# A new order of the attention stages: next rows turned ahead of the sums, second norm behind the maxima, ranks and scatter an iteration later

### Which function is being tuned?

```python
h = concat([cls, patches @ W + b, txt], axis=1)          # (16, 165, 256)
x = layernorm(h)
Q, K, V = split(x @ W_qkv.T); Q, K = rope(Q), rope(K)
h = h + softmax(causal(Q @ K.T / 4)) @ V @ W_o.T
x2 = layernorm(h)
gate_vals, idx = top_k(x2 @ router_w, 2); gates = softmax(gate_vals)
for each row and each of its two experts e:
    out = gelu(x2 @ w1[e] + b1[e]) @ w2[e] + b2[e]
    y += gate * (layernorm(x2 + out) * gamma[e] + beta[e])
h = h + y
```

### Which lines change?

Each engine's list is reordered. TensorE turns the rows of image b+1 in iteration b, ahead of the sums of image b-2; the second norm's turned rows and the logits of image b-3 go behind the sums and the values; the ranks of an image are made in the iteration after its logits, from bank A6 (the logits stay in A7), and slots and scatter follow an iteration later too. GpSimd now begins with the rotation, then the first norm of the next image, the scatter, the low halves, all six selects, the second norm and the tail select. ScalarE and VectorE follow suit, both weight conversions of an iteration serve the same block, and the pipeline has one iteration more.

```diff
@@ banks @@
+        LG, RK = (bank[:, 0:2 * E].rearrange("p (a e) -> p a e", a=2) for bank in (A7, A6))
...
@@ rounds @@
 
-            for b in range(3):
+            for b in range(5):
                 one(b, b % 2)
-            with eng.Fori(0, (NB - 4) // 2) as g:
-                one(g * 2 + 3, 1)
-                one(g * 2 + 4, 0)
-            for b in range(NB - 1, NB + 3):
+            with eng.Fori(0, (NB - 6) // 2) as g:
+                one(g * 2 + 5, 1)
+                one(g * 2 + 6, 0)
+            for b in range(NB - 1, NB + 4):
                 one(b, b % 2)
 
         CONSTS = [(ident, "ident"), (ident_b, "ident_b"), (mask_m, "mask_m"), (mask_t, "mask_t"),
...
@@ -281,32 +283,30 @@
             load_rows(H, 0, s["h_in"])
             for par in range(2):
                 sp.dma_start(KA[6:71:64, par, :, 0:S], a["ones_row"]).then_inc(s["rows_in"], 16)
-            load_w1(0)
 
             def one(b, par):
-                if there(b) and there(b - 1):
-                    await_(sp, "w1lo", b)
-                    load_w1(b)
                 if there(b + 1):
                     await_(sp, "xn_ok", b + 1)
                     load_rows(H, b + 1, s["h_in"])
-                if there(b - 1):
-                    await_(sp, "w2lo", b - 1)
-                    load_w2(b - 1)
+                if there(b):
+                    await_(sp, "w1lo", b)
+                    load_w1(b)
+                    await_(sp, "w2lo", b)
+                    load_w2(b)
+                if there(b - 4):
+                    store_h2(b - 4)
                 if there(b - 3):
-                    store_h2(b - 3)
+
+                    normed, stored = b - 3, 32 * (b - 3)
+                    if not isinstance(b, int):
+                        normed, stored = sp.to_reg(normed), sp.to_reg(stored)
+                    await_(sp, "x2_ok", normed)
+                    await_(sp, "h2_out", stored)
+                    load_rows(HR, b - 3, s["hr_in"])
                 if there(b):
                     spread(b, par)
                 if there(b - 1):
                     move_maxima(b - 1, 1 - par)
-                if there(b - 2):
-
-                    normed, stored = b - 2, 32 * (b - 2)
-                    if not isinstance(b, int):
-                        normed, stored = sp.to_reg(normed), sp.to_reg(stored)
-                    await_(sp, "x2_ok", normed)
-                    await_(sp, "h2_out", stored)
-                    load_rows(HR, b - 2, s["hr_in"])
 
             rounds(sp, one)
             sp.wait_ge(s["h2_out"], 32 * NB)
...
@@ -396,25 +397,23 @@
             rsqrt(mv1, rs1, nm1, nb1, "1", 0)
 
             def one(b, par):
-                if there(b - 2):
-                    select(b - 2, range(2))
                 if there(b):
                     rope(b)
-                if there(b - 2):
-                    select(b - 2, range(2, 4))
-                if there(b - 3):
-                    rsqrt(mv2, rs2, nm2, nb2, "2", b - 3)
+                if there(b + 1) and there(b):
+                    rsqrt(mv1, rs1, nm1, nb1, "1", b + 1)
+                if there(b - 4):
+                    scatter(b - 4)
                 if there(b):
                     lows(b)
                 if there(b - 2):
+                    select(b - 2, range(4))
                     select(b - 2, range(4, 6))
-                if there(b + 1) and there(b):
-                    rsqrt(mv1, rs1, nm1, nb1, "1", b + 1)
+                if there(b - 3):
+                    rsqrt(mv2, rs2, nm2, nb2, "2", b - 3)
                 if there(b - 2):
                     select_tail(b - 2)
                 if there(b - 3):
                     gates(b - 3)
-                    scatter(b - 3)
 
             rounds(pool, one)
             pool.wait_ge(s["scattered"], 64 * NB)
...
@@ -502,37 +501,35 @@
                 nc.scalar.activation(ed[:, :, :], df[:, :, :], ACT.Exp).then_inc(s["ed_ok"], 1)
 
             def one(b, par):
-                if there(b):
-                    x_high(b, par)
                 if there(b - 3):
                     o_high(b - 3)
                 if there(b - 2):
                     exps(b - 2, 0)
+                if there(b):
+                    highs(b)
                 if there(b - 1):
                     v_copy(b - 1, 1 - par)
+                if there(b + 1) and there(b):
+                    xn_apply(b + 1)
                 if there(b - 2):
                     exps(b - 2, 1)
+                    exps(b - 2, 2)
+                    exps(b - 2, 3)
                 if there(b):
-                    highs(b)
-                if there(b - 2):
-                    exps(b - 2, 2)
+                    w_high(b, 0)
+                if there(b + 1) and there(b):
+                    x_high(b + 1, 1 - par)
                 if there(b - 3):
                     x2_apply(b - 3)
-                if there(b - 2):
-                    exps(b - 2, 3)
+                if there(b):
+                    w_high(b, 1)
                 if there(b - 3):
                     x2_turned(b - 3)
                     x2_copy(b - 3)
-                if there(b - 1):
-                    w_high(b - 1, 1)
-                if there(b + 1) and there(b):
-                    xn_apply(b + 1)
-                if there(b - 3):
                     gate_exp(b - 3)
-                if there(b):
-                    w_high(b, 0)
 
             xn_apply(0)
+            x_high(0, 0)
 
             rounds(act, one)
 
...
@@ -636,10 +633,10 @@
             def choose(b, link):
                 wait_apart(dve, s["lg_ps"], b + 1, s["cleared"])
                 for half in range(2):
-                    ins = nc.vector.max(m8[:, half, :], A7[:, half * E:(half + 1) * E])
+                    ins = nc.vector.max(m8[:, half, :], LG[:, half, :])
                 link(ins, alone=True)
                 for half in range(2):
-                    ins = nc.vector.max_index(i8[:, half, :], m8[:, half, :], A7[:, half * E:(half + 1) * E])
+                    ins = nc.vector.max_index(i8[:, half, :], m8[:, half, :], LG[:, half, :])
                 link(ins)
                 nc.vector.tensor_tensor(df[:, :, :], m8[:, :, 1:2], m8[:, :, 0:1], ALU.subtract).then_inc(s["df_ok"], 1)
 
@@ -652,47 +649,48 @@
 
             def place(b, link):
                 dve.wait_ge(s["rk_ps"], b + 1)
-                ranked = A7[:, 32:32 + 2 * E].rearrange("p (a c e) -> p a c e", a=2, c=1).to_broadcast([P, 2, 2, E])
+                ranked = RK[:, :, :].rearrange("p a (c e) -> p a c e", c=1).to_broadcast([P, 2, 2, E])
                 nc.vector.tensor_tensor(prod[:, :, :, :], onehot[:, :, :, :], ranked, ALU.mult)
                 link(nc.vector.tensor_tensor(run[:, :], run[:, :], cnt[:, 0, :], ALU.add))
                 nc.vector.tensor_reduce(slotf[:, :, :], prod[:, :, :, :], AX.X, ALU.add)
                 link(nc.vector.tensor_tensor(run[:, :], run[:, :], cnt[:, 1, :], ALU.add))
+                await_(dve, "scattered", 64 * b)
                 nc.vector.tensor_copy(slotu[:, :, :], slotf[:, :, :]).then_inc(s["slot_ok"], 1)
 
             norm1_stats(0)
+            x_low(0, 0)
 
             def one(b, par):
-                link = Chain(dve, s["route_step"], (b - 3) * RS, s["cleared"])
-                if there(b):
-                    x_low(b, par)
+                link = Chain(dve, s["place_step"], (b - 4) * 2, s["cleared"])
+                link2 = Chain(dve, s["route_step"], (b - 3) * RS, s["cleared"])
                 if there(b - 3):
                     o_low(b - 3)
+                if there(b):
+                    rotate(b)
+                if there(b - 4):
+                    place(b - 4, link)
+                if there(b + 1) and there(b):
+                    norm1_stats(b + 1)
                 if there(b - 1):
                     maxima(b - 1, 0)
-                if there(b):
-                    rotate(b)
-                if there(b - 1):
                     maxima(b - 1, 1)
-                if there(b - 3):
-                    residual(b - 3, link)
-                if there(b - 1):
                     maxima(b - 1, 2)
                     maxima(b - 1, 3)
+                if there(b - 3):
+                    residual(b - 3, link2)
+                if there(b):
+                    w_low(b, 0)
+                if there(b - 1):
                     maxima_turned(b - 1, 1 - par)
                 if there(b + 1) and there(b):
-                    norm1_stats(b + 1)
-                if there(b - 3):
-                    choose(b - 3, link)
-                if there(b - 1):
-                    w_low(b - 1, 1)
+                    x_low(b + 1, 1 - par)
+                if there(b):
+                    w_low(b, 1)
                 if there(b - 2):
                     o_sums(b - 2)
                     o_norm(b - 2)
                 if there(b - 3):
-                    place(b - 3, link)
-                    assert link.n == RS, link.n
-                if there(b):
```

(44 more changed lines are left out.)

### Where does the old version spend its time?

One profiled execution on the slowest core, in us unless ns is written; L12 is line 12 of the kernel. 1 busy time (PEld: TensorE's weight loads), 2 busy tenths in 40 slices (PEclk: granted clock), 3 DMA queues, 4 the chain that ended last, 5 costly groups with the idle time before them and its releaser, 6 DMA issues. The chain is left out here.

```text
span 805.4 us, 22294 instructions
## 1 busy us (share of the span) xinstructions
PE 602.0 (75%) x7096; PEld 483.1 (60%) x7097; DVE 469.5 (58%) x1207; ACT 341.8 (42%) x734; POOL 439.4 (55%) x576
## 2 busy tenths in 40 slices
PE   6335787777787877786774300999999999999991
PEld 4223565555665555564553200889989889988771
DVE  1136777667776676775662312368666667665752
ACT  1014445444344444434433100656555556555550
POOL 4024466666666676736655330056666666666663
PEclk9667877878877787876876655899999999999996
DMA  6233332333332243331321019112323322223211
GB/s 204 73 86 88 97 99 71 110 112 109 109 110 83 80 113 109 109 106 44 105 70 36 26 48 314 28 37 47 53 39 52 52 48 42 37 41 48 41 22 20
DMA packets 77133, 62.84 MB, mean 78 GB/s; under 512 B 38949, under 2 KB 72182, under 8 KB 76694
## 3 DMA queue, kind: packets, MB, share of 16 engines
q1 hardware_dynamic: 59862, 44.00, 19.6%
q0 software_dynamic: 14224, 11.95, 9.3%
q10 hardware_dynamic: 2992, 6.17, 2.3%
HBM read 36.28 MB, written 17.54 MB: 67 GB/s over the span
## 5 line engine op out<-in xcount | busy, mean ns | idle before, releaser
L1078 PE MATMUL HP<-xh,W1H 128*128 128x256 f16 (+1 forms) x464 | 119.9, 260 | 1.6 <-issue 0.8
L1079 PE MATMUL HP<-xl,W1H 128*128 128x256 f16 (+1 forms) x464 | 118.8, 258 | 0.0
L1080 PE MATMUL HP<-xh,W1L 128*128 128x256 f16 (+1 forms) x464 | 118.8, 258 | 0.0
L392 POOL DMA_INDIRECT slots<-XR,slotu x64 | 79.3, 1239 | 67.3 <-DVE slotu L660 46.7
L1093 PE MATMUL OP<-W2H,hh 128*128 x392 | 106.8, 273 | 0.2
L1095 PE MATMUL OP<-W2H,hl 128*128 x392 | 106.8, 273 | 0.0
L1094 PE MATMUL OP<-W2L,hh 128*128 x392 | 106.8, 273 | 0.0
L1137 ACT ACTIVATE hf<-HP,b1s 128x256 f32<-128x256 f32 (+1 forms) x232 | 88.3, 431 | 22.9 <-PE HP L1080 22.9
L1318 POOL TENSOR_TENSOR xb<-X,b2s 128x512 f32<-128x512 f32 (+1 forms) x29 | 30.1, 1040 | 122.4 <-DVE r L1248 97.8
L1240 DVE TENSOR_TENSOR hl<-hf,hh 128x512 f16<-128x512 f32 (+1 forms) x116 | 74.2, 648 | 28.4 <-ACT hh L1147 28.2
L1330 POOL DMA_INDIRECT out<-y,du x49 | 81.3, 1659 | 13.9 <-issue 11.6
(11 more groups left out here) (196 smaller groups left out, 1564.3 us busy)
## 6 DMA issues: line engine op xcount, KB each, us to landing
stg<-in_w SPq DMA_DIRECT2D x32, 512.0 KB, 4.9
X<-slots SPq DMA_DIRECT2D x20, 258.0 KB, 2.7
QA<-qkh SPq DMA_DIRECT2D x64, 41.2 KB
KA<-qkh SPq DMA_DIRECT2D x64, 41.2 KB
out<-HR SPq DMA_DIRECT2D x16, 128.0 KB
W2L<-in_patch_t SPq DMA_DIRECT2D x6, 288.0 KB, 8.4
H<-in_txt SPq DMA_DIRECT2D x16, 91.0 KB
HR<-in_txt SPq DMA_DIRECT2D x16, 91.0 KB
```

What stands on the lines that cost most here:

```text
L392: nc.gpsimd.indirect_dma_start(out=a["slots"], out_offset=bass.IndirectOffsetOnAxis(ap=slotu[0:n, half, c:c + 1], axis=0), in_=XR[0:n, hal ...
L1078: mm(out, wh, xh[:, par, k, 0:n], start=(k == 0), stop=False)
L1079: mm(out, wh, xl[:, par, k, 0:n], start=False, stop=False)
L1080: ins = mm(out, wl, xh[:, par, k, 0:n], start=False, stop=(k == KD - 1))
```

### What were the times without the change?

| what | value |
| --- | --- |
| median of 3 runs | 811.07 us |
| the profiled execution's own time | 807.35 us |
| its span | 805.4 us |
| mean granted TensorE clock | 0.831 of full speed |
| busy, share of span: TensorE / weight load / VectorE / ScalarE / GpSimd | 75% / 60% / 58% / 42% / 55% |
| first scatters of two successive images | 209.65 and 234.10 us |
| last scatter of the attention stage | 470.08 us |

### What happened to the run time?

New time over old: 1.0496, so slower.

The changed kernel takes 851.98 us (median of 4 runs, 851.41 to 852.82) against 811.71 us before (4 runs, 810.54 to 813.04): a ratio of 1.0496, 95% interval 1.0475 to 1.0517. It is 40 us slower. The profiled execution took 852.45 us with a span of 850.8 us and a mean granted TensorE clock of 0.809, against 807.35, 805.4 and 0.831; so the two traces lie 45 us apart, 5 us more than the medians.

The account below looks back on a forecast made before the run. It took a loop through GpSimd's line and TensorE as the bound: 4.4 + 0.5 + 15.1 + 5.2 = 25.2 us per iteration against 24.4, 10 us over twelve full iterations. Likeliest 816 us, range 800 to 831 us.

Parts of the forecast that it names:

- GpSimd's line: GpSimd from rope to tail select: 16.3 us of work per iteration, less 2.1 us gates, with 0.9 us between scatters, about 15.1 us.
- TensorE's small waits: TensorE's waits for the normed rows and the low halves, 3.2 us per iteration, which the change takes away.
- GpSimd's wait for slots: GpSimd waits 3.0 us per iteration for the slots; the change takes this away, as ranks and slots belong to an earlier iteration.
- its first wait: First norm's statistics, after the slots on VectorE, ahead of GpSimd's line: about half a microsecond more per iteration.
- three gaps between scatters: Time between the four scatters on GpSimd, 0.9 us, counted in the line of about 15.1 us.
- The way back: Sums' end, turned rows, values, logits until next query projection, 5.2 us, then query projection and rotation, 4.4 us.
- The end: First four iterations scatter nothing and may win a few microseconds; the extra last iteration gives some back; neither sized.
- The counter-case: TensorE keeps its higher clock; projection, values, logits take 2 us less; loop closes in 23.2 us, 797 us; faster: 0.28.

### Why was the prediction right in direction and wrong in size?

The prediction was slower, likeliest 816 us in a range of 800 to 831 us; the kernel took 851.98 us. It added an iteration up to 25.2 us, 0.8 us over the 24.4 us that it read before; measured are 27.3 us, 3.5 us over 23.85. What failed is the size of its largest term, GpSimd's line.

**The mechanism held.** The prediction said that the change takes away TensorE's small waits and GpSimd's wait for slots, but puts nearly all of GpSimd's work into one line between the rotated queries and the sums. That is what the trace shows. Before, the scatter also stood in a loop, ahead of the second norm that TensorE waited for; but the low halves, the first norm and the last selects came behind that norm in GpSimd's list and so, by the lists, off that way. After, the loop is: rotation, 18.0 us of GpSimd from its last step (rope) to the tail select with the scatter in the middle, the end of the sums, turned rows, values, logits, the next projection and rotation, 9.3 us. That makes 27.3 us per iteration against 23.85 us, and TensorE, busy 18.5 us in both, stands 4.5 us ahead of the sums.

**The main cause is the place of the scatter in that line.** With the scatter and its gates behind the tail select and nothing waiting for its landing, an iteration took 25.4 us instead of 27.3, and the kernel 832.39 us instead of 851.98: 19.6 us, half of the loss. TensorE kept its new order. A kernel with the same extra buffers and copies, but the scatter where the change put it, took 27.4 us per iteration and 863.16 us; of the 30.8 us to it about 10 lie in the last iterations, where its scatter waits for the copies, and say little of the place. Part of the gain may be the end of the collision between VectorE and GpSimd told of below, which went with the scatter: at most 0.9 us per iteration, not tested apart. The other half of the loss stays open: that kernel is still 2.4% over the one before, and its line then waits for the second norm's statistics on VectorE, which waits 1.5 us per iteration for the residual's rows from DRAM.

**The iteration before was taken too long.** The prediction read 24.4 us from one pair of scatters. But the iterations before are 23.25 and 24.45 us by turns, and it had taken a long one; over eight the mean is 23.85 us. Half a microsecond of the increase was lost there, 6 us over eleven iterations.

**The line was mis-sized: 15.6 us forecast with its first wait, 18.0 measured.** The forecast was GpSimd's busy time less the gates, plus three gaps between scatters, plus half a microsecond. Three things are in no busy time of before. The first norm waits 1.2 us for its statistics, not 0.5. The first scatter starts 0.7 us after the norm; before, it stood in the wait for slots, where no such delay can be seen (behind the tail select it starts after 0.2 us). And the six selects take 3.64 us instead of 2.77, because VectorE's conversion of the low half of W1, a weight block, now runs beside them; where it doesn't, with the scatter moved, they take 2.77 again. Together that is 2.3 us per iteration (0.7, 0.7 and 0.9), 25 us over the eleven: the largest part of the miss.

**The way back was about right.** 9.6 us were forecast for what TensorE and VectorE do between the tail select and the next rope, 9.3 measured. TensorE's work of the way back runs at a granted clock of 0.78, and the logits take 1.06 us instead of 1.9.

**The end was not sized.** From the rope of image 15 to the last scatter the change took 90.1 us instead of 83.4. The prediction counted on a few microseconds won in the first four iterations and some given back by the extra one, without a figure for either; the gain was 5.4 us by the rope of image 3, but only 0.8 us at the next one, and the end cost 6.7 us.

**The counter-case did not come.** It had TensorE, rid of its small waits, keep its higher clock and the iteration close in 23.2 us. The granted clock over whole iterations fell from 0.79 to 0.75.

**Shortening the line by a little gave nothing.** With the first norm's statistics made ahead of the slots on VectorE, the line to the tail select was 1.2 us shorter and the time the same, 851.8 us: TensorE was granted 0.59 and 0.73 by turns instead of 0.78 on the way back, and worked 0.8 us longer per iteration. With zeros written for W1's low half the line was 0.5 us shorter, the grant 0.73 to 0.76 and the time 851.59 us. The Trainium skill, "TensorE: Matmul & The Clock Gate", section "What's actually happening", says that the clock is set by how busy the array has been. The trace shows the lower clock and its cost; but ahead of the sums TensorE had stood idle for less time, 3.4 us per iteration instead of 4.5, so it doesn't show why the grant fell here.

**The collision on GpSimd's side is real and small in the line.** VectorE's conversion of W1, 1.23 us before, takes 4.45 us beside GpSimd's low halves and selects, which themselves lose 0.9 us. Writing zeros from one buffer instead took 0.68 us alone and 3.97 us there, and the time stayed at 851.59 us. The Trainium skill, "SBUF — State Buffer", section "Who interferes with whom", says that a VectorE instruction with two SBUF inputs, or in a fast two-port mode, shares a port pair with GpSimd, and that one of the two waits for the other. The trace agrees, with 3.2 us lost by the conversion and 0.9 by the selects. That VectorE's next steps lose nothing by the 3.2 us is shown by a kernel with these steps, the turned maxima and the turned rows' low halves, ahead of the conversion: they came about 4 us earlier and it took 854.51 us. No run ended the collision with the scatter still in the line, so what it costs alone stays open.

### What carries over to other kernels?

An engine at half load can still be the loop: put down, for the new order, which of its items stand between one engine's result and the next engine's start, and add them in sequence with their waits, not as busy time. Work that only has to be done once per iteration, such as a scatter, belongs behind the item that another engine waits for; and when it is moved, whoever reuses its buffer must not wait for its landing. Take the length of an iteration over several iterations, from the same event. And when a kernel built for comparison misses its own expectation, find where its time lies before its whole difference is put down to the cause.

### What was not expected of the hardware?

With the scatter behind the tail select, its rows came free 3.7 to 6.6 us after its last issue had ended, about as long as the four issues themselves (5.7 us with their gaps in the changed kernel). A VectorE instruction of 0.68 us beside back-to-back GpSimd instructions took 3.97 us: it ended only near the end of the selects. Lines shorter by 1.2 and by 0.5 us on GpSimd were paid back by a granted TensorE clock of 0.59 and 0.73, and of 0.73 to 0.76, where it had been 0.78.
